# Two mixture-of-experts stages: eight buffers for the rows fetched back, and router inputs scaled in the copy of their transposes

## The diff under test

Three parts. The rows fetched back get a ring of eight buffers in place of four in both mixture stages, and GpSimd's share of the next norm is emitted four fetches later (four images at top 1, two at top 2). In the 8-expert stage the transposes that feed the router read the normalised rows before scale and bias; ScalarE and VectorE apply both as they copy the transposes out of PSUM, from a small table by feature that is loaded in addition. The scaled rows are still made for the experts: GpSimd's scale of a group waits for its transposes, and VectorE's bias stands behind the routing. Third, the weights of the first two experts are both requested ahead of the wait for placement, and the first expert's are split ahead of the expert loop, before x gets the attention's sum.

```
+AHEAD = 8
...
-        self.gathered = s.ring("gathered", 4, [P, D])
+        self.gathered = s.ring("gathered", AHEAD, [P, D])
...
     def gpsimd_fetch(self):
-        pool, router = self.k.nc.gpsimd, self.router
+
+        k, pool, router = self.k, self.k.nc.gpsimd, self.router
+        later = GB // router.top
         for stored in self.stored:
             pool.wait_ge(*stored.at(router.E // 2))
-        for n in range(B * router.top):
-            b, i = n // router.top, n % router.top
-            if n >= 4:
-                pool.wait_ge(*self.added.at(n - 3))
-            pool.indirect_dma_start(
-                out=self.gathered[n % 4][0:T, :], out_offset=None, in_=self.y,
-                in_offset=bass.IndirectOffsetOnAxis(ap=router.get[i][0:T, b:b + 1], axis=0),
-                bounds_check=router.E * router.cap - 1, oob_is_err=False).then_inc(self.back[n % 4].tick(), 16)
-            if i == router.top - 1:
-                self.k.nxt.gpsimd(b)
+        for b in range(B + later):
+            for i in range(router.top if b < B else 0):
+                n = b * router.top + i
+                if n >= AHEAD:
+                    pool.wait_ge(*self.added.at(n - AHEAD + 1))
+                pool.indirect_dma_start(
+                    out=self.gathered[n % AHEAD][0:T, :], out_offset=None, in_=self.y,
+                    in_offset=bass.IndirectOffsetOnAxis(ap=router.get[i][0:T, b:b + 1], axis=0),
+                    bounds_check=router.E * router.cap - 1, oob_is_err=False).then_inc(self.back[n % AHEAD].tick(), 16)
+            if b >= later:
+                k.nxt.gpsimd(b - later)
...
+            def weights(e):
+                if e >= 2:
+                    sp.wait_ge(*w1_lo.at(e - 1))
+                sp.dma_start(w1[e % 2][:], k.A["L2_ffn_moe_w1"][e].rearrange("(c p) n -> p c n", p=P)
+                             ).then_inc(w1_loaded[e % 2].tick(), 16)
+                if e >= 2:
+                    sp.wait_ge(*w2_lo.at(e - 1))
+                sp.dma_start(w2[e % 2][:], k.A["L2_ffn_moe_w2"][e].rearrange("(c p) n -> p c n", p=P)
+                             ).then_inc(w2_loaded[e % 2].tick(), 16)
+
             rows.sync_clear()
+            for e in range(2):
+                weights(e)
+            sp.wait_ge(*rows.all_placed())
...
-                        sp.wait_ge(*w1_lo.at(e - 1))
-                    sp.dma_start(w1[e % 2][:], k.A["L2_ffn_moe_w1"][e].rearrange("(c p) n -> p c n", p=P)
-                                 ).then_inc(w1_loaded[e % 2].tick(), 16)
-                    if e >= 2:
-                        sp.wait_ge(*w2_lo.at(e - 1))
-                    sp.dma_start(w2[e % 2][:], k.A["L2_ffn_moe_w2"][e].rearrange("(c p) n -> p c n", p=P)
-                                 ).then_inc(w2_loaded[e % 2].tick(), 16)
-                    if e == 0:
-                        sp.wait_ge(*rows.all_placed())
+                        weights(e)
...
-                        pe.wait_ge(*rows_done.at((g + 1) * GB))
+                        pe.wait_ge(*norm2.normed(g * GB + GB - 1))
+                        pe.wait_ge(*norm2.normed(g * GB + GB - 2))
...
+            def w1_whole(e):
+                act.wait_ge(*w1_loaded[e % 2].at(e // 2 + 1))
+                act.activation(w1_parts[:, 0], w1[e % 2][:], ACT.Copy).then_inc(w1_hi.tick(), 1)
...
-                    if m == HC // 2:
-                        act.wait_ge(*w2_loaded[e % 2].at(e // 2 + 1))
-                        act.activation(w2_parts[:, 0], w2[e % 2][:], ACT.Copy).then_inc(w2_hi.tick(), 1)
+                    if m == HC // 2 and e >= 1:
+                        w2_whole(e)
...
+                if e >= 1:
+                    w1_whole(e)
...
+            act.wait_ge(*ln2_columns_loaded.at(1))
             for g in range(NG):
                 key = ("lnT", g, 0)
                 act.wait_ge(*one.full(key))
-                act.activation(k.xnT[:, 0, g * GC:(g + 1) * GC], one.tile(key)[:, 0:GC], ACT.Copy
-                               ).then_inc(one.free(key), 1)
+                act.activation(k.xnT[:, 0, g * GC:(g + 1) * GC], one.tile(key)[:, 0:GC], ACT.Identity,
+                               bias=ln2_columns[:, DC:DC + 1], scale=ln2_columns[:, 0:1]).then_inc(one.free(key), 1)
             router.scalar()
+            w1_whole(0)
+            w2_whole(0)
...
+            dve.wait_ge(*ln2_columns_loaded.at(1))
+            for g in range(NG):
+                key = ("lnT", g, 1)
+                dve.wait_ge(*one.full(key))
+                dve.tensor_scalar(k.xnT[:, 1, g * GC:(g + 1) * GC], one.tile(key)[:, 0:GC], ln2_columns[:, 1:2],
+                                  ln2_columns[:, DC + 1:DC + 2], ALU.mult, ALU.add).then_inc(one.free(key), 1)
+            router.vector(one)
+            dve.wait_ge(*ln2_loaded.at(1))
             for b in range(B):
-                if b == 0:
-                    dve.wait_ge(*ln2_loaded.at(1))
                 dve.wait_ge(*scaled.at(b + 1))
                 dve.tensor_tensor(normed[0:T, b, :], normed[0:T, b, :], ln2[0:T, D:2 * D], ALU.add
                                   ).then_inc(rows_done.tick(), 1)
+            w1_rest(0)
+            w2_rest(0)
+            for b in range(B):
                 dve.tensor_tensor(k.x[0:T, b, :], k.x[0:T, b, :], k.xn[0:T, b, :], ALU.add).then_inc(x_added.tick(), 1)
-            for g in range(NG):
-                key = ("lnT", g, 1)
-                dve.wait_ge(*one.full(key))
-                dve.tensor_copy(k.xnT[:, 1, g * GC:(g + 1) * GC], one.tile(key)[:, 0:GC]).then_inc(one.free(key), 1)
-            router.vector(one)
...
+                if b % GB == 0:
+                    for c in range(DC):
+                        pool.wait_ge(*one.full(("lnT", b // GB, c)))
```

More of the change, by code:

```diff
@@ L886, in __init__ @@
         self.stored = [s.flag(f"rows_stored{i}", 16) for i in range(2)]
-        self.back = [s.flag(f"rows_back{i}", 16) for i in range(4)]
+        self.back = [s.flag(f"rows_back{i}", 16) for i in range(AHEAD)]
         self.added = s.flag("rows_added")
@@ L937, in vector_add @@
             b, i = n // router.top, n % router.top
-            dve.wait_ge(*self.back[n % 4].at(n // 4 + 1))
+            dve.wait_ge(*self.back[n % AHEAD].at(n // AHEAD + 1))
             if i:
                 dve.wait_ge(*self.added.at(n))
-            dve.scalar_tensor_tensor(out=k.x[0:T, b, :], in0=self.gathered[n % 4][0:T, :],
+            dve.scalar_tensor_tensor(out=k.x[0:T, b, :], in0=self.gathered[n % AHEAD][0:T, :],
                                      scalar=router.gate[i][0:T, b:b + 1], in1=k.x[0:T, b, :], op0=ALU.mult,
@@ L3093, in moe_transformer @@
         ln2, ln2_loaded = s.row("L2_ln2")
+        ln2_columns, ln2_columns_loaded = s.plain("L2_ln2_columns")
         normed = s.sb("ln2_rows", [P, B, D])
@@ L3187, in scalar, with w2_whole @@
         def scalar():
+            def w1_whole(e):
+                act.wait_ge(*w1_loaded[e % 2].at(e // 2 + 1))
+                act.activation(w1_parts[:, 0], w1[e % 2][:], ACT.Copy).then_inc(w1_hi.tick(), 1)
+            def w2_whole(e):
+                act.wait_ge(*w2_loaded[e % 2].at(e // 2 + 1))
+                act.activation(w2_parts[:, 0], w2[e % 2][:], ACT.Copy).then_inc(w2_hi.tick(), 1)
             def hidden(e):
@@ L3208, in transposed @@
                     act.activation(xT[:, 0, c, :], one.tile(("xT", e, c))[:, 0:cap], ACT.Copy).then_inc(xT_hi.tick(), 1)
-                act.wait_ge(*w1_loaded[e % 2].at(e // 2 + 1))
-                act.activation(w1_parts[:, 0], w1[e % 2][:], ACT.Copy).then_inc(w1_hi.tick(), 1)
+                if e >= 1:
+                    w1_whole(e)
             for g in range(NG):
                 norm2.scalar_group(g)
+            act.wait_ge(*ln2_columns_loaded.at(1))
             for g in range(NG):
@@ L3228, in vector, with w1_rest, w2_rest @@
         def vector():
+            def w1_rest(e):
+                dve.wait_ge(*w1_hi.at(e + 1))
+                dve.tensor_tensor(w1_parts[:, 1], w1[e % 2][:], w1_parts[:, 0].bitcast(F32), ALU.subtract
+                                  ).then_inc(w1_lo.tick(), 1)
+            def w2_rest(e):
+                dve.wait_ge(*w2_hi.at(e + 1))
+                dve.tensor_tensor(w2_parts[:, 1], w2[e % 2][:], w2_parts[:, 0].bitcast(F32), ALU.subtract
+                                  ).then_inc(w2_lo.tick(), 1)
             def hidden(e):
@@ L3234, in hidden @@
                                       ).then_inc(h_lo.tick(), 1)
[L3235 to L3238, removed]
+                    if m == HC // 2 and e >= 1:
+                        w2_rest(e)
             def expert_out(e):
@@ L3253, in transposed @@
                                       ALU.subtract).then_inc(one.free(key), 1)
-                dve.wait_ge(*w1_hi.at(e + 1))
-                dve.tensor_tensor(w1_parts[:, 1], w1[e % 2][:], w1_parts[:, 0].bitcast(F32), ALU.subtract
-                                  ).then_inc(w1_lo.tick(), 1)
+                if e >= 1:
```

(2 more changed lines are left out.)

## The computation

```
# L2_ffn: 8 experts, top 2, room for 500 rows in each
x = _ln(hidden_after_attn, ln2_weight, ln2_bias).reshape(-1, H)
probs = softmax(x @ router_weight); top_p, top_i = top_k(probs, 2)
top_p = top_p / sum(top_p)
...                                     # rows of each expert, in order of tokens
act = gelu(einsum('ech,ehf->ecf', exp_in, moe_w1), approximate=False)
exp_out = einsum('ecf,efh->ech', act, moe_w2).reshape(N_EXP * cap, H)
moe = zeros((N, H)).at[padded_ids].add(exp_out * padded_probs)
return hidden_after_attn + moe.reshape(S, B, H)

# L0_ffn: 16 experts, top 1, room for 100 rows in each
y = einsum('ech,ehd->ecd', relu(einsum('ecd,edh->ech', buf, W1) + b1), W2) + b2
out = y[idx, safe_pos] * gate[:, None]
```

## The kernel as it stood

| | before |
|---|---|
| time, median of 3 | 3839.18 us (3837.24 to 3849.84) |
| profiled execution: time, span | 3845.21 us, 3843.9 us |
| granted TensorE clock, mean | 0.886 |
| busy PE, PEld | 3045.4 us (79%), 2411.9 us (63%) |
| busy DVE, ACT, POOL | 2050.5 (53%), 1338.2 (35%), 646.4 us (17%) |
| HBM read, written | 116.44 MB, 18.02 MB |

### Its profile

The page is one execution under the profiler, slowest core; times in us unless marked ns, Lnnn a source line. Parts: engine busy times, 40 slices in busy tenths (PEclk is TensorE's granted clock), DMA queues, the critical chain, the costliest instruction groups (busy, mean ns, idle before and its releaser), DMA issues.

```text
span 3843.9 us, 67992 instructions
## 1 busy us (share of the span) xinstructions
PE 3045.4 (79%) x27044; PEld 2411.9 (63%) x27044; DVE 2050.5 (53%) x4881; ACT 1338.2 (35%) x3077; POOL 646.4 (17%) x512
## 2 busy tenths in 40 slices
PE   6997574888999997588788876825863869999996
PEld 3665474556888885355566664624862548788884
DVE  4566502555666666622567664552434655555554
ACT  1111032224444454311344443203431225555552
POOL 2333102001232222000000000031003003223231
PEclk9999687988999998788888887957985989999998
DMA  3000482001000000100100000023311010000000
GB/s 86 1 1 17 154 283 74 8 5 65 14 10 14 10 10 24 39 0 0 30 17 17 13 11 6 2 79 97 113 42 41 2 57 13 9 12 10 9 5 26
DMA packets 94151, 136.95 MB, mean 36 GB/s; under 512 B 14898, under 2 KB 72186, under 8 KB 93712
## 3 DMA queue, kind: packets, MB, share of 16 engines
q1 hardware_dynamic: 87696, 124.65, 10.3%
q0 software_dynamic: 6144, 7.96, 0.7%
HBM read 116.44 MB, written 18.02 MB: 35 GB/s over the span
## 4 chain that ended last, share of the span: by engine, by line
PE 61%; issue 14%; DVE 12%; ACT 5%; POOL 4%; DMA 3%; POOLq 1%; SPq 1%; ACTq 0%; DVEq 0%
PE bank L394 41%; PE bank L1622 4%; PE scores L1596 3%; PE scores L1219 3%; PE bank L1608 2%; PE bank L2017 2%; DVE neg_max L1272 1%; PE scores L1208 1%; PE bank L1248 1%; POOL L_expert_in L911 1%; DVE o L628 1%; PE scores L1985 1%; POOL gathered L927 1%; PE bank L1231 1%; POOL o L663 1%
## 5 line engine op out<-in xcount | busy, mean ns | idle before, releaser
L1870 POOL TENSOR_TENSOR probs<-probs,softmax_small 100x722 f32<-100x722 f32 x256 | 353.2, 1401 | 886.2 <-DVE softmax_small L1806 886.2
L394 PE MATMUL bank<-Wv_hi,context_hi_lo 128*128 128x512 f32 (+3 forms) x960 | 322.1, 383 | 44.8 <-DVE context_hi_lo L1742 35.5
L394 PE MATMUL bank<-context_hi_lo,Wk_hi 128*128 128x362 f32 x1152 | 316.4, 356 | 3.7 <-DVE probsT L2166 3.7
L252 POOL TENSOR_TENSOR rstd<-rstd,minus_half 100x4 f32<-100x4 f32 x56 | 57.8, 1033 | 1354.6 <-DVE rstd L234 1354.3
L394 PEld LDWEIGHTS bank<-context_hi_lo,Wk_hi 128*128 128x128 f32 x1152 | 200.4, 189 | 44.3 <-DVE probsT L2166 4.7
L394 PEld LDWEIGHTS bank<-Wv_hi,context_hi_lo 128*128 128x128 f32 (+1 forms) x960 | 174.5, 186 | 82.4 <-issue 51.5
L322 PE MATMUL bank<-ident,xn 100*128 100x100 f32 x384 | 58.8, 314 | 182.2 <-ACT xn L259 117.4
L1608 PE MATMUL bank<-ident,probs 100*128 100x100 f32 (+1 forms) x1536 | 173.0, 257 | 23.1 <-DVE kT L1765 12.6
L394 PE MATMUL bank<-context_hi_lo,Wk_lo 128*128 128x362 f32 x576 | 189.0, 328 | 0.0
L1608 PEld LDWEIGHTS bank<-ident,probs 100*128 100x128 f32 (+1 forms) x1536 | 158.3, 152 | 47.4 <-DVE kT L1765 16.0
L1711 ACT ACTIVATE probs<-probs,softmax_small 100x361 f32<-100x361 f32 x256 | 150.0, 589 | 101.6 <-DVE softmax_small L1795 101.6
(11 more groups left out here) (391 smaller groups left out, 7217.2 us busy)
## 6 DMA issues: line engine op xcount, KB each, us to landing
w<-in_L_ffn_W SPq DMA_DIRECT2D x32, 1024.0 KB, 10.3
contextT<-in_ctxT SPq DMA_DIRECT2D x64, 361.0 KB, 3.0
w<-in_L_ffn_moe_w SPq DMA_DIRECT2D x16, 1024.0 KB, 9.3
L_expert_in<-zero SPq DMA_DIRECT2D x8, 500.0 KB
expert_in<-L_expert_in SPq DMA_DIRECT2D x8, 500.0 KB
L_expert_out<-expert_out SPq DMA_DIRECT2D x8, 500.0 KB
L_xattn_Wq<-in_L_xattn_Wq SPq DMA_DIRECT2D x2, 1024.0 KB
L_xattn_Wo<-in_L_xattn_Wo SPq DMA_DIRECT2D x2, 1024.0 KB
```

Of the source, the lines that this page charges most:

```text
L394: ins = pe.matmul(out, lhsT, rhs, start=(i == 0), stop=(i == len(pairs) - 1))
L1870: pool.tensor_tensor(p, p, inv.unsqueeze(2).broadcast_to([T, 2, S2]), ALU.mult).then_inc(normalised.tick(), 1)
```

## A guess before measuring

The prediction took a serial chain of small steps, not TensorE's matmuls, to bound the kernel. It summed 16 + 3 + 6 + 10.5 + 9 to about 44 us of 3839, left a little for VectorE, and forecast 3796 us, range 3784 to 3809.

## Timing with the edit

Change in run time: -1.0%.

The change takes the median from 3838.21 us (four executions, 3833.81 to 3849.84) to 3801.02 us (four, 3797.19 to 3803.52). The ratio is 0.9895, with a 95% interval of 0.9877 to 0.9912: about 34 to 47 us less.

A forecast was written before the change was run, and what follows sets the result against it.

The forecast's parts named there:

- Router: 8-expert stage, last normalised rows to logits: unscaled transposes start the logits near 2534 to 2535 us, saving about 16 us.
- Bias adds said to hide behind placing: 8-expert stage: VectorE's bias adds, moved behind the routing, would be hidden while GpSimd places rows; no size given.
- a little: Unsized allowance for bias adds and weight splits that run on VectorE while GpSimd writes its placement lists.
- First expert: 8-expert stage: earlier weight fetches take 3 us off the rows' landing; splitting weights during placement frees about 6 us.
- Fetches: Loops fetching rows back: GpSimd no longer stops for the norm's variance, saving 10.5 us (8-expert) and 9 (16-expert).
- with eight buffers it can fetch on: Reason given for the fetching gain in both mixture stages: eight buffers let GpSimd continue; 10.5 and 9 us.
- The 9: 16-expert fetching: 9 of 14 us saved, as VectorE's own adding and normalising becomes the limit.
- The way to the other side: 900 us behind the stage: TensorE's clock some 5% lower, giving 3840 us; within 0.3% got 0.03, slower 0.02.
- the five gains: Savings forecast in both mixture stages: router 16, first rows 3, early split 6, fetching 10.5 and 9 us.

## Afterwards

### Why the prediction was nearly right

The main cause of the 37 us is that serial waits went away around two routers, while every engine kept its work: 21 us of stops in the two loops in which GpSimd fetches rows back, and 17 us between the norm and the router's logits, of which 4 to 12 came back as a new wait. The two profiled executions differ by 42.8 us, and the changed pieces account for 42.3 of it: 17.3 less ahead of the logits, 10.7 and 10.4 in the two loops that fetch rows back, 6.6 in the experts and 2.2 in the first expert's load, against 4.4 more in placing and 0.5 between logits and placement. The rest, in unchanged code, is 3.4 less between the two stages against 2.3 more ahead of the first fetch and smaller amounts.

- **Router, said to save 16 us.** Right in mechanism and, as a piece of the trace, in size. The logits waited 20.6 us behind the last normalised row, because their transposes stood behind GpSimd's scale and VectorE's bias; now they wait 3.3. With the old feed alone put back, the wait was 20.6 us again, and the kernel took 3809.6 us against 3801.0. That is 8.6 us of time, half of the 17.3: part of the difference is that placing is shorter with the old feed (44.7 us against 47.2), the rest is not accounted for.
- **Bias adds said to hide behind placing, with "a little" left for VectorE's work beside it.** This step failed in size. The bias adds, the weight split and x's sum now run while GpSimd writes 32 placement lists of 1.0 us (one list is one indirect DMA instruction of GpSimd), and a list caught beside them is held until a VectorE instruction ends, in some traces the last of a long run. In the change's trace one list took 4.8 us and placing 4.4 us more; in two further kernels that place with the same code, one list took 12.9 us and placing 12 more. So 4 to 12 of the router's 17 us are given back. With the split and the sum moved out of placing, the longest list was 1.4 us, placing took 43.2 us instead of 47.2, and the kernel took 3795.6 us; that this is faster than the change's 3801.0 is not shown by the times alone, whose intervals overlap.
- **First expert, said to save 6 us by its early split and 3 by its rows landing sooner.** Right: 6.6 and 2.2. With only the split moved back (and VectorE kept quiet during placing in both kernels), the experts took 235.3 us against 230.0. The rows landed in 6.8 to 7.1 us wherever the second expert's weights were requested early, and in 8.7 and 9.0 where late.
- **Fetches, said to save 10.5 us in the 8-expert stage and 9 in the other.** Right in size, 10.4 and 10.7, but the reason given was wrong: "with eight buffers it can fetch on". With four buffers and the norm's turn four fetches later, the loops took 51.7 and 35.6 us, where the change takes 52.0 and 33.2. With eight buffers and the norm's turn in its old place they took 62.5 and 44.0 us, as before the change. GpSimd stopped because the norm's power stood in its own queue ahead of the next fetches, with an input that was not ready. Buffers add 2.4 us, in one stage. The 9 was a mis-sized term: the stops in the 16-expert loop were 3.4, 4.8 and 4.8 us, 13 together and not 14, and the limit by VectorE's own work, for which 5 was taken off, cost about 2: two waits of 0.5 us, and a last one that grew from 4.9 to 6.0.
- **The way to the other side, a lower clock behind the stage.** It exists, but is far smaller than the 42 us that it would need. In two of eight traces the stretch behind the stage took 917 us instead of 909 to 911, with a mean granted clock of 0.84 instead of 0.87 to 0.88 in its first 300 us. One of those two kernels has the faster fetching and one has not, and the change's own trace shows 0.88.

The forecast of 3796 us stands 5 us below the median of 3801. The sum was 44 us, against 42.3 in the traces, and some of this nearness is luck: the five gains were forecast at 44.5 and measured 47.2, and a loss of 4.9, for which under 2 was left, took the difference back. With the long list of 12.9 us, which the same code showed twice, the loss would have been about 8 us larger. The two medians differ by less, 37 us: the traced execution of before, at 3845.21 us, was 7 us above its median and that of after 1 us above its own. Unchanged code between the two stages differs by up to 11 us between traces (1838.0 to 1848.9), and a single execution says no more than that.

### What to carry to other kernels

When an engine stops in a loop, look first at what stands next in its own queue: moving one instruction whose input comes late behind a few that are ready gave 21 us here, and doubling the buffers almost none of it. What is moved out of a critical chain lands beside something else: before filling an idle engine, ask whose work it will stand next to. A change that gains 17 us and gives back 4 to 12 by chance looks like noise in the times; cut at the same events, the traces show both.

### What the runs showed of the hardware

GpSimd's lists for an indirect DMA, whose offsets stand in SBUF, take 1.0 us each and can be held by VectorE through many instructions, not only one. Caught beside `TENSOR_TENSOR` instructions with both inputs in SBUF that follow each other without a pause, lists took 1.68, 2.44, 3.17, 4.77 and, in two kernels, 12.94 us. Each ended 0.9 us (the one of 2.44 us, 1.1 us) behind the end of a VectorE instruction: about the length of a list by itself. A pause of VectorE is not needed for that: the lists of 2.44 and 4.77 us came free between two instructions that follow each other at once, while those of 12.94 us were held through the rest of the bias adds, both splits and x's sum. Others in the same stretch got through in 1.0 to 1.4 us. What decides it is open, and the start alone does not: the second list started 3.16 us behind the first bias add in five kernels, and took 1.14, 1.16, 3.17 and twice 12.94 us. Fetching, where VectorE's additions have pauses between them, shows no list above 1.19 us in any trace.

The same two engines met in the kernel before too: there VectorE's additions of the bias and of x's sum took 0.94 us each while GpSimd scaled rows beside them, up to 2541.5 us in its trace, and 0.41 us from 2541.7 on. The transposes, and so the logits, waited for these additions.

On the Trainium skill's page "SBUF — State Buffer", the section "Who interferes with whom" says that a VectorE instruction with two SBUF inputs contends with a GpSimd instruction that reads SBUF; the traces agree, with 12.94 us against 0.99. The same section says that its probe did not show `tensor_tensor` stalling a DMA that GpSimd issues. For indirect DMAs these runs show otherwise, and the measurement decides. A plain DMA issued by GpSimd was not tried, nor whether it is the offsets' read that waits.
